# Last rotated-query add moved to GpSimd, scores released bank by bank, and four engine orders of a fused Flamingo kernel rewritten

## The edit

GpSimd adds the rotated halves of all 8 pairs, and VectorE's addition for pair 7 with its semaphore is gone. The first attention's second set of scores (`scores(1)`) waits for the maximum of each bank by itself, and each bank's scores are announced as they are ready; the one filler matmul ahead of them is gone. Fold 1 is copied by VectorE, no longer by ScalarE, and both early folds are copied behind VectorE's first copy of turned rows. The four tuples of the latent attention have new orders; the work in them is the same.

```diff
@@ -146,33 +146,33 @@
-PE_LATENT = (("heads", 0), ("heads", 1), ("spread", 0), ("heads", 2), ("queries", 0), ("queries", 1), ("rest_queries", 0),
-             ("rest_queries", 1), ("fold", 13), ("heads", 3), ("fold", 14), ("queries", 2), ("rest_queries", 2),
-             ("reduced", 0), ("rest_reduced", 0), ("heads", 4), ("queries", 3), ("rest_reduced", 1), ("scores", 0),
-             ("rest_queries", 3), ("reduced", 1), ("queries", 4), ("heads", 5), ("reduced", 2), ("scores", 1),
-             ("rest_queries", 4), ("rest_reduced", 2), ("heads", 6), ("reduced", 3), ("fold", 15), ("scores", 2),
-             ("rest_reduced", 3), ("turned", 0), ("queries", 5), ("rest_queries", 5), ("values", 0), ("reduced", 4),
-             ("scores", 3), ("rest_reduced", 4), ("turned", 1), ("queries", 6), ("rest_queries", 6), ("heads", 7),
-             ("scores", 4), ("rest_reduced", 5), ("turned", 2), ("queries", 7), ("rest_queries", 7), ("reduced", 5),
-             ("values", 1), ("scores", 5), ("output", 0), ("output", 1), ("turned", 3), ("rest_reduced", 6), ("reduced", 6),
-             ("reduced", 7), ("values", 2), ("scores", 6), ("rest_reduced", 7), ("turned", 4), ("scores", 7), ("values", 3),
-             ("turned", 5), ("output", 2), ("values", 4), ("output", 3), ("turned", 6), ("output", 4), ("values", 5),
-             ("turned", 7), ("output", 5), ("values", 6), ("values", 7), ("output", 6), ("output", 7))
-ACT_LATENT = (("heads", 0), ("heads", 1), ("heads", 2), ("fold", 13), ("heads", 3), ("fold", 14), ("reduced", 0),
-              ("heads", 4), ("reduced", 1), ("scores", 0), ("split", 0), ("heads", 5), ("split", 1), ("split", 2),
-              ("reduced", 2), ("scores", 1), ("heads", 6), ("split", 3), ("fold", 15), ("split", 4), ("reduced", 3),
-              ("scores", 2), ("split", 5), ("values", 0), ("split", 6), ("split", 7), ("reduced", 4), ("scores", 3),
-              ("split", 8), ("split", 9), ("heads", 7), ("scores", 4), ("reduced", 5), ("values", 1), ("scores", 5),
-              ("reduced", 6), ("values", 2), ("reduced", 7), ("scores", 6), ("values", 3), ("scores", 7), ("values", 4),
-              ("values", 5), ("values", 6), ("values", 7))
-POOL_LATENT = (("queries", 0), ("queries", 1), ("queries", 2), ("queries", 3), ("scaled", 0), ("low", 0), ("queries", 4),
-               ("scaled", 1), ("low", 1), ("low", 2), ("scaled", 2), ("queries", 5), ("low", 3), ("scaled", 3),
-               ("queries", 6), ("scaled", 4), ("low", 4), ("low", 5), ("scaled", 5), ("low", 6), ("scaled", 6), ("low", 7),
-               ("scaled", 7), ("low", 8), ("low", 9))
+PE_LATENT = (("heads", 0), ("heads", 1), ("spread", 0), ("queries", 0), ("queries", 1), ("rest_queries", 0),
+             ("rest_queries", 1), ("heads", 2), ("fold", 13), ("fold", 14), ("heads", 3), ("rest_reduced", 0),
+             ("queries", 2), ("queries", 3), ("reduced", 0), ("rest_queries", 2), ("rest_queries", 3), ("scores", 0),
+             ("rest_reduced", 1), ("heads", 4), ("reduced", 1), ("fold", 15), ("queries", 4), ("heads", 5),
+             ("rest_reduced", 2), ("scores", 1), ("reduced", 2), ("rest_queries", 4), ("heads", 6), ("rest_reduced", 3),
+             ("reduced", 3), ("scores", 2), ("turned", 0), ("queries", 5), ("rest_queries", 5), ("values", 0),
+             ("reduced", 4), ("scores", 3), ("turned", 1), ("rest_reduced", 4), ("queries", 6), ("rest_queries", 6),
+             ("heads", 7), ("scores", 4), ("turned", 2), ("queries", 7), ("rest_reduced", 5), ("rest_queries", 7),
+             ("reduced", 5), ("values", 1), ("scores", 5), ("reduced", 6), ("values", 2), ("rest_reduced", 6), ("output", 0),
+             ("turned", 3), ("output", 1), ("rest_reduced", 7), ("scores", 6), ("reduced", 7), ("turned", 4), ("values", 3),
+             ("scores", 7), ("values", 4), ("turned", 5), ("output", 2), ("output", 3), ("turned", 6), ("output", 4),
+             ("values", 5), ("turned", 7), ("output", 5), ("values", 6), ("values", 7), ("output", 6), ("output", 7))
+ACT_LATENT = (("heads", 0), ("heads", 1), ("heads", 2), ("fold", 13), ("fold", 14), ("heads", 3), ("split", 0), ("split", 1),
+              ("reduced", 0), ("heads", 4), ("scores", 0), ("reduced", 1), ("fold", 15), ("split", 2), ("split", 3),
+              ("heads", 5), ("reduced", 2), ("scores", 1), ("heads", 6), ("reduced", 3), ("split", 4), ("split", 5),
+              ("scores", 2), ("values", 0), ("split", 6), ("split", 7), ("reduced", 4), ("scores", 3), ("split", 8),
+              ("heads", 7), ("split", 9), ("scores", 4), ("reduced", 5), ("values", 1), ("reduced", 6), ("scores", 5),
+              ("values", 2), ("reduced", 7), ("scores", 6), ("values", 3), ("scores", 7), ("values", 4), ("values", 5),
+              ("values", 6), ("values", 7))
+POOL_LATENT = (("queries", 0), ("queries", 1), ("low", 0), ("low", 1), ("queries", 2), ("queries", 3), ("scaled", 0),
+               ("low", 2), ("low", 3), ("queries", 4), ("scaled", 1), ("low", 4), ("queries", 5), ("scaled", 2), ("low", 5),
+               ("queries", 6), ("scaled", 3), ("scaled", 4), ("low", 6), ("queries", 7), ("scaled", 5), ("low", 7),
+               ("low", 8), ("scaled", 6), ("low", 9), ("scaled", 7))
 DVE_LATENT = (("queries", 0), ("queries", 1), ("queries", 2), ("scores", 0), ("queries", 3), ("sums", 0), ("scores", 1),
               ("queries", 4), ("sums", 1), ("scores", 2), ("turned", 0), ("queries", 5), ("sums", 2), ("scores", 3),
               ("turned", 1), ("queries", 6), ("sums", 3), ("scores", 4), ("turned", 2), ("sums", 4), ("queries", 7),
-              ("scores", 5), ("turned", 3), ("sums", 5), ("scores", 6), ("turned", 4), ("scores", 7), ("sums", 6),
+              ("scores", 5), ("turned", 3), ("sums", 5), ("scores", 6), ("turned", 4), ("sums", 6), ("scores", 7),
               ("turned", 5), ("sums", 7), ("turned", 6), ("turned", 7))
 FIRST_REDUCED = {p: min(("rest_reduced", "reduced"), key=lambda stage: PE_LATENT.index((stage, p))) for p in range(HP)}
@@ -190,11 +190,11 @@
 POINTS = list(FOLDED)
 FOLD_BANK = (7, 6, 7, 3, 4, 5, 7, 2, 6, 3, 7, 0, 3, 0, 1, 4)
-FOLD_BY_DVE = (0, 12)
+FOLD_BY_DVE = (0, 1, 12)
 TURNED_BANK = (4, 5, 0, 1)
-WARM = {"start": 18, "scores": 1, "norm": 0, "gelu": 3, "y": 0, "router": 3}
+WARM = {"start": 18, "norm": 0, "gelu": 3, "y": 0, "router": 3}
 def folds_before(point):
@@ -460,8 +460,8 @@
         folded, fold_act, fold_dve = sem("folded"), sem("fold_act"), sem("fold_dve")
         c_var, xc_ready, hT_ready, hT_dve, hT_act, spread_ready, deviations, tables_ready = (
             sem(n) for n in ("c_var", "xc_ready", "hT_ready", "hT_dve", "hT_act", "spread_ready", "deviations", "tables_ready"))
-        heads_ready, heads_sb, lq_ready, lq_turned, roped, last_roped, qr_ready, q_pair_sb = (
-            sem(n) for n in ("heads_ready", "heads_sb", "lq_ready", "lq_turned", "roped", "last_roped", "qr_ready", "q_pair_sb"))
+        heads_ready, heads_sb, lq_ready, lq_turned, roped, qr_ready, q_pair_sb = (
+            sem(n) for n in ("heads_ready", "heads_sb", "lq_ready", "lq_turned", "roped", "qr_ready", "q_pair_sb"))
         ls_ready, lneg_ready, lexp_done, linv_ready, lscaled, lpT_ready, lpT_sb, lpv_done = (
             sem(n) for n in ("ls_ready", "lneg_ready", "lexp_done", "linv_ready", "lscaled", "lpT_ready", "lpT_sb", "lpv_done"))
         ctxT_sb, lout_done = sem("ctxT_sb"), sem("lout_done")
@@ -635,10 +635,8 @@
             def add_turned(p):
-                if p < HP - 1:
-                    g.wait_ge(lq_turned, p + 1)
-                    nc.gpsimd.tensor_tensor(own_cos[p % 2][:], own_cos[p % 2][:], partner_sin[p % 2][:], ALU.add
-                                            ).then_inc(roped, 1)
+                g.wait_ge(lq_turned, p + 1)
+                nc.gpsimd.tensor_tensor(own_cos[p % 2][:], own_cos[p % 2][:], partner_sin[p % 2][:], ALU.add).then_inc(roped, 1)
             def scale_probs(p):
                 g.wait_ge(linv_ready, p + 1)
@@ -747,8 +745,6 @@
             for s in range(SETS + 1):
                 if s < SETS:
                     exps(s)
-                if s == 0:
-                    copy_folds("scores")
                 if s == SETS:
                     absolutes(0)
                 if s >= 1:
@@ -973,14 +969,17 @@
                 if s == 0:
                     pe.wait_ge(keysT_sb, 1)
                     pe.wait_ge(qT_sb_dve, 1)
-                else:
+                elif s >= 2:
                     pe.wait_ge(negmax_ready, GROUPS * s)
                 if s == 2:
                     pe.wait_ge(qT_sb_act, 1)
                 for g in range(GROUPS):
-                    last = nc.tensor.matmul(bank[g][:, 0:T], qT[strip(g), s], keysT[strip(g)], start=True, stop=True)
-                last.then_inc(scores_ready, 1)
+                    if s == 1:
+
+                        pe.wait_ge(negmax_ready, g + 1)
+                    nc.tensor.matmul(bank[g][:, 0:T], qT[strip(g), s], keysT[strip(g)], start=True, stop=True
```

(16 more changed lines are left out.)

## The computation

```python
# first layer, attention: q = rms(norm(x)), k = rms(ctx), rotated
scores = jnp.einsum('bgnqd,bgkd->bgnqk', qg, k) * scale
attn = softmax(where(causal, scores, -1e30)); out = attn @ v; x += tanh(g) * out @ w_out.T
...
# second layer, latent attention: 16 heads, 128 queries, 128*2 keys
q_hk = (hidden_q @ Wq.T).reshape(B, S, 16, 128)
q_big = einsum('bshk,hkq->bshq', q_hk, w_kc_q)            # 192 wide
q_big = q_big * cos + rotate_half(q_big) * sin
q_r = einsum('bshq,hqr->bhsr', q_big, W_qr)
scores = einsum('bhsr,bhlr->bhsl', q_r, k_r); attn = softmax(scores)
ctx = (attn @ kv_r) by w_kc_kv, then @ Wo.T; x += tanh(g) * ctx
...
# then a mixture of 64 experts, top 8, as 16 quads
```

## Where the time went without the edit

| what | value |
|---|---|
| time, median of 3 runs | 130.26 us (130.18 to 130.31) |
| profiled execution | 130.31 us, span on its slowest core 128.5 us |
| spans of cores 0 to 7 | 128.5, 126.2, 127.4, 128.1, 128.5, 126.5, 127.8, 125.5 us |
| mean granted TensorE clock of cores 0 to 7 | 0.973, 0.999, 0.987, 0.973, 0.973, 0.987, 0.973, 0.999 |
| core 0, busy us in the span | PE 116.9, DVE 86.5, ACT 76.8, POOL 53.9 |
| core 0, 62 to 66 us | PE busy 3.82 of 4.00, granted clock 1.00 |
| core 0, 66 to 70 us | PE busy 1.31 of 4.00, granted clock 0.86 |
| core 0, 70 to 74 us | PE busy 4.00 of 4.00, granted clock 0.50 |
| core 0, 74 to 78 us | PE busy 4.00 of 4.00, granted clock 0.78 |
| core 7, 66 to 70 us | PE busy 1.43 of 4.00, granted clock 1.00, as behind it |
| DMA, until about 80 us | 300 to 350 GB/s, nearly without a gap |

### Profiler output for the unedited kernel

One profiled execution on the slowest core, in us unless ns is written; L12 is line 12 of the kernel. 1 busy time (PEld: TensorE's weight loads), 2 busy tenths in 40 slices (PEclk: granted clock), 3 DMA queues, 4 the chain that ended last, 5 costly groups with the idle time before them and its releaser, 6 DMA issues.

```text
span 128.5 us, 2606 instructions; the slowest of 8 cores (125.5 to 128.5 us)
## 1 busy us (share of the span) xinstructions
PE 116.9 (91%) x880; PEld 84.7 (66%) x880; DVE 86.5 (67%) x203; ACT 76.8 (60%) x191; POOL 53.9 (42%) x96
## 2 busy tenths in 40 slices
PE   5959898999789999999946999899999999999991
PEld 2335476655669776777733677478688888888880
DVE  0957977769753977889894534366398788688421
ACT  4436999897951418997404340366496877776330
POOL 5570999969130353999993389030000000000000
PEclk9999999999999999999997579999999999999999
DMA  4899999999999999999999997200000000000001
GB/s 116 171 313 291 317 351 309 305 335 321 317 343 321 324 332 314 319 328 335 316 335 350 338 329 272 90 0 3 5 3 0 0 0 5 0 0 0 0 0 41
DMA packets 6492, 25.21 MB, mean 196 GB/s; under 512 B 720, under 2 KB 1616, under 8 KB 6224
## 3 DMA queue, kind: packets, MB, share of 16 engines
q1 hardware_dynamic: 6192, 24.89, 59.9%
q10 hardware_dynamic: 288, 0.16, 0.5%
HBM read 24.92 MB, written 0.13 MB: 195 GB/s over the span
## 4 chain that ended last, share of the span: by engine, by line
PE 72%; DVE 15%; DMA 3%; ACT 2%; issue 2%; POOL 2%; SPq 0%; DVEq 0%; POOLq 0%; ACTq 0%
PE pair_bank L1284 18%; PE pair_bank L1309 11%; PE pair_bank L1132 5%; PE pair_bank L1202 3%; DMA qin<-queries_in 3%; PE pair_bank L1009 3%; PE pair_bank L1298 3%; PE pair_bank L1214 3%; PE pair_bank L902 3%; PE pair_bank L1229 3%; PE pair_bank L1238 2%; DVE own_cos L1518 2%; PE pair_bank L893 2%; PE pair_bank L1149 2%; PE pair_bank L982 2%
## 5 line engine op out<-in xcount | busy, mean ns | idle before, releaser
L1576 DVE TENSOR_TENSOR act_u<-silu,pair_bank 128x256 f32<-128x256 f32 x16 | 6.7, 421 | 9.0 <-ACT silu L861 8.2
L861 ACT ACTIVATE silu<-pair_bank,rstd 128x256 f32<-128x256 f32 (+1 forms) x17 | 7.8, 463 | 6.9 <-PE pair_bank L1284 6.8
L800 ACT ACTIVATE probs_all<-pair_bank,lneg 128x256 f32<-128x256 f32 x16 | 7.5, 473 | 6.3 <-DVE lneg L1522 6.3
L640 POOL TENSOR_TENSOR own_cos<-own_cos,partner_sin 128x384 f32<-128x384 f32 x7 | 7.0, 1004 | 9.5 <-DVE partner_sin L1514 9.5
L647 POOL TENSOR_SCALAR probs_all<-probs_all,linv 128x256 f32<-128x256 f32 x16 | 7.5, 482 | 5.0 <-DVE linv L1528 5.0
L1132 PE MATMUL pair_bank<-hT,query_raw 128*128 128x128 f32 x64 | 8.6, 279 | 0.6 <-ACT hT L789 0.6
L871 ACT COPY actT<-pair_bank 128x256 f32<-128x256 f32 x16 | 6.0, 373 | 4.6 <-PE pair_bank L1298 3.6
L1534 DVE COPY probsT_all<-pair_bank 128x512 f32<-128x512 f32 x8 | 5.5, 689 | 4.7 <-PE pair_bank L1214 4.7
L953 PE MATMUL pair_bank<-filler 128*128 128x512 bf16 x25 | 7.4, 444 | 1.3 <-POOL filler L525 1.3
L1132 PEld LDWEIGHTS pair_bank<-hT,query_raw 128*128 128x128 f32 x64 | 7.7, 192 | 1.4 <-issue 1.4
L427 POOL TENSOR_TENSOR own_low<-own_quads,w_high 128x256 fp32r<-128x256 f32 x12 | 8.4, 729 | 0.0
(11 more groups left out here) (248 smaller groups left out, 330.3 us busy)
## 6 DMA issues: line engine op xcount, KB each, us to landing
fold_raw<-experts SPq DMA_DIRECT2D x6, 768.0 KB, 23.9
fold_raw<-fold_w SPq DMA_DIRECT2D x8, 512.0 KB, 16.7
query_raw<-query_w SPq DMA_DIRECT2D x8, 448.0 KB, 19.6
own_quads<-experts SPq DMA_DIRECT2D x4, 768.0 KB, 20.7
query_raw<-experts SPq DMA_DIRECT2D x4, 768.0 KB, 24.4
w_raw<-w SPq DMA_DIRECT2D x2, 1024.0 KB, 11.6
w_raw<-experts SPq DMA_DIRECT2D x2, 768.0 KB, 23.1
par<-params SPq DMA_DIRECT2D x1, 640.0 KB, 16.6
```

Of the source, the lines that this page charges most:

```text
L640: nc.gpsimd.tensor_tensor(own_cos[p % 2][:], own_cos[p % 2][:], partner_sin[p % 2][:], ALU.add).then_inc(roped, 1)
L800: last = nc.scalar.activation(probs[p % 4][:, j], pair_bank[scores_pair(p)][:, j, 0:T], ACT.Exp, bias=lneg[:, h:h + 1], accum_out=lsum[:, ...
L861: nc.scalar.activation(silu[n % 2][:, 0:w], bank[n % 4][:, 0:w], ACT.Silu, scale=rstd[:]).then_inc(silu_done, 1)
```

## A guess before measuring

The prediction took TensorE to bound the latent attention, stopped near 65 us by VectorE's last addition. 130.3 - 2.3 (waits) - 2.3 (clock) - 0.2 (first attention) + 0.2 (orders) = 125.7 us, lowered to 125.4, range 123.6 to 127.6 us.

## On the chip

Run time went down by 3.7%.

The changed kernel took 125.53 us (median of 4 runs, 125.34 to 125.64) beside 130.28 us for the kernel before on the same chip: ratio 0.963, 95% interval 0.961 to 0.965. That is 4.75 us less. The profiled execution's span on its slowest core is 123.8 us (before 128.5).

What follows compares the result with a forecast made beforehand.

Steps and rivals of the forecast that it cites:

- the addition stands behind GpSimd: Latent attention, last pair: VectorE's 3.03 us addition waits behind four GpSimd subtractions rather than working; GpSimd does the shape in 1.01 us.
- 2.3 of the 2.86 us of waiting are saved: Latent attention: with the addition on GpSimd, ending near 66.3 us, TensorE's waits of 1.81 and 1.05 us shrink by 2.3 us.
- the low clock costs 3.0 us, and 2.3 of it come back: After TensorE's waits core 0's clock falls to 0.50; its span exceeds core 7's by 3.0 us, of which 2.3 is saved.
- 0.2 us from the first attention: First attention: VectorE's idle 0.50 us goes, another copy of about 0.4 us comes; with its other waits, 0.2 us saved.
- the new orders open gaps, +0.2 us in all: TensorE elsewhere, GpSimd being nearly full: minus 0.1 us for gains of order, plus 0.3 us for small gaps.
- The strongest way to the other side: GpSimd delays additions of pairs 2 and 4 to 7, TensorE waits 5 us, a clock falls: about 131 us; slower given 0.04.
- The sum: Whole kernel: 130.3 - 2.3 - 2.3 - 0.2 + 0.2 = 125.7 us, lowered to 125.4 in case the clock is kept wholly.

## Review

### Why the prediction was right, and where its terms were not

**Main cause, shown.** The kernel before let VectorE add the last pair's rotated halves, both read from SBUF, while GpSimd ran four subtractions on SBUF data. That addition began at 64.54 us and ended at 67.57, 0.41 us after GpSimd's group ended at 67.16: 3.03 us for an instruction that takes 0.56 us with GpSimd idle, and 1.67 us behind two subtractions. TensorE idled 1.81 us for it and 1.05 us for its consequences, and on six of eight cores its granted clock then fell (to 0.50 on four, 0.72 in the mean of 69 to 75 us on two). With only this addition moved to GpSimd, ahead of the subtractions, and nothing else changed, the kernel took 125.49 us (before 130.01, ratio 0.966, interval 0.961 to 0.971); the full change took 125.53 (before 130.28, ratio 0.963, interval 0.961 to 0.965). The latent attention takes 40.78 us in both.

The Trainium skill's page "SBUF — State Buffer", section "Who interferes with whom", states that a VectorE instruction with two SBUF inputs contends with a GpSimd instruction that reads SBUF, that the port pair they share is an exclusive lock, and that the order of issue decides who blocks. These traces agree, with 0.56, 1.67 and 3.03 us for one and the same addition. They show more than one instruction of waiting: the addition stood through all of GpSimd's gapless group, two or four instructions long.

**Step "the addition stands behind GpSimd": right.** It was read from two end times that lay 0.4 us apart. With only the four subtractions put later, and the addition still VectorE's, it took 0.56 us.

**Step "2.3 of the 2.86 us of waiting are saved": right in size, in part by luck.** 1.81 + 1.05 = 2.86 us became 0.57 us, which is 2.29. By the length of the latent attention on a core that kept its clock it is 42.91 - 40.78 = 2.1 us. Two misses of 0.7 us cancelled in it. The new GpSimd order puts three more low parts ahead of the addition, and on core 0 it ended at 67.00 us, not at the 66.3 I had put down, and not much before the 67.57 of before. But TensorE also came to it at 66.49 us, where it had come at 65.83: the new order puts a product of 0.61 us ahead (the values of pair 2), and the latent attention began 0.16 us later in this execution. The second wait is gone wholly, because VectorE was free at 64.8 us instead of 67.6, so that the next maxima, exponentials and copy no longer arrive late.

**Step "the low clock costs 3.0 us, and 2.3 of it come back": undersized.** It came back whole. With filler matmuls in the two waits and VectorE's stall left in, the clock stayed at 1.00 on all cores in the profiled execution, the kernel took 127.44 us (before 130.01, ratio 0.980), and the latent attention took 42.91 to 42.95 us on cores 0, 3 and 7, where core 0 of the kernel before had 45.74. So the clock cost 2.8 us on that core, and 2.6 us of the kernel's time. The 3.0 us were a difference of whole spans, not of this stretch. I had given 0.3 us back by lowering the sum, and so counted 2.6 of 2.8 us.

**Step "0.2 us from the first attention": nothing on the slowest core.** What bounds that stretch there is not the attention. VectorE's sum of weight magnitudes stands ahead of its first softmax inverse, and waits for GpSimd, which started when the weights w1 landed. VectorE's idle time ahead of it, in the kernel before and in the changed one, core 0:

```profile
19.85 0.42 DVE L1412 TENSOR_REDUCE w_abs<-mout 128x1 f32<-128x256 f32 x1 [0.95 <-POOL mout L575]
```

```profile
20.03 0.42 DVE L1406 TENSOR_REDUCE w_abs<-mout 128x1 f32<-128x256 f32 x1 [1.65 <-POOL mout L575]
```

VectorE came to it at 18.38 us instead of 18.90 and waited 0.70 us longer. Even that lead isn't the change's: in this execution the first scores began 0.71 us earlier (8.41 us, before 9.12). GpSimd's first instruction after w1 starts at 12.94 and 13.10 us, the latent attention at 37.24 and 37.40: 24.30 us apart in both. With the first attention's part of the change alone core 7 has 12.42 and 36.74, 24.32 us apart, and the kernel took 129.91 us beside 130.01 (ratio 0.999, interval 0.996 to 1.003), which alone would not exclude 0.2 us.

The path of the attention itself became a little shorter. From the first scores to the point where VectorE comes to that sum it takes 9.79 us on seven of eight cores before and 9.67 on six of eight after, 0.12 us less. VectorE's idle 0.50 us ahead of the second set did not go, as I had counted; it became 0.32 us, here on core 1 of the changed kernel (on core 0 it was 0.62):

```profile
12.08 0.42 DVE L1378 CUSTOM_DVE_ANT_0 masked<-pair_bank,c_sb 128x256 f32<-128x256 f32 x1 [0.32 <-PE pair_bank L981]
```

The gain can show only where w1 lands early and the attention is the last to arrive. From the first scores to the latent attention it is 27.65 us on core 7 of the kernel before and 27.48 on core 3 of the changed one. Neither was its kernel's slowest core. I had read the rows from 8 to 18 us and not what the stretch meets at 20 us.

**Step "the new orders open gaps, +0.2 us in all": near nothing.** The latent attention takes 40.78 us with the old orders and the addition moved, and 40.78 with the new ones. The old order's wait lies at a late transposition (0.61 us, for scaled probabilities), the new one's at the last pair's product (0.57 us). The two kernels' ratios overlap, so a difference below 0.5% of the whole stays open.

**The strongest way to the other side** (GpSimd delays each pair's addition, the clock falls all the same) did not happen: between 40 and 66 us the changed kernel's TensorE shows no wait for GpSimd on any core.

**The sum** came within 0.13 us of the measured 125.53, closer than its terms were. As savings, the waits (2.3 us, measured 2.1) and the first attention (0.2, measured 0) were counted 0.2 us too high each, the clock (2.6, measured 2.8) and the orders (a loss of 0.2, measured 0) 0.2 us too low each. That these four misses cancel is luck.

Open: why the clock of cores 1 and 7 had not fallen after the same two waits as the others had.

### What to carry to other kernels

An instruction of VectorE with two SBUF operands that takes several times its usual length is to be read against GpSimd's timeline: if it ends just behind a GpSimd group, place or order is the cure, not the instruction. A short stall on a helper engine can cost TensorE more in clock than in waiting (here 2.8 us beside 2.1), so price both, and from the same stretch on a core that kept its clock. Before counting a gain in one stage, follow that stage to the point where another chain joins it and see who waits there.

### What the runs showed of the hardware that I had not expected

- VectorE's 128x384 addition from SBUF took 0.56 us with GpSimd idle, 1.67 us behind two GpSimd subtractions and 3.03 us behind four; GpSimd's own instructions were not slowed (1.40 us for two with the addition standing behind them, 1.43 without; 2.78 for four in either case). It did not get its turn between two GpSimd instructions.
- Two waits of 1.81 and 1.05 us, with about 0.9 us of work between them, were followed by a granted clock of 0.50 (1.2 GHz) on most cores. A wait of 1.4 us, with the addition back on VectorE under the new orders, was not in the profiled execution (0.998 or more on all cores). In three more executions of that kernel 4 of 24 cores had 0.986 in the mean, the value of the two cores before whose clock was low for a shorter time (0.987). These four weren't traced, so what their clock fell after is not shown.
